# Four message-passing layers on a graph: all tiles of three sums from counts, none from gathered rows

## What was changed

`PICKS` and all that serves it goes: the picked lists and their loads, `near_rows` and its stores, the gathers, the onehots beside the turns, the picked product, and the small steps in the setup that place each list and see that it fits. All 14 tiles of a pair of blocks go through `product`. The rest of the kernel stays.

```diff
-PICKS, CHUNKS = (TB - 1, 2 * TB - 1), 19
-RUN = CHUNKS * P
-PICKED = [2 * TB * i + t for i in range(DITERS) for t in PICKS]
-DENSE = [t for t in range(2 * TB) if t not in PICKS]
-NP_PAIR, ND_PAIR = len(PICKS), len(DENSE)
+ND_PAIR = 2 * TB
...
         def counts_in(sp, k, each=None):
             def block_of(i, h):
-                for o, t in enumerate(DENSE):
-                    if t // TB != h:
-                        continue
-                    u, g = o % 2, ND_PAIR * i + o
+                for t in range(h * TB, (h + 1) * TB):
+                    u, g = t % 2, ND_PAIR * i + t
...
         def product(pe, k, i, t, to, of, end):
-            o = DENSE.index(t)
-            u, n = o % 2, ND_PAIR // 2 * (DITERS * k + i) + o // 2
+            u, n = t % 2, ND_PAIR // 2 * (DITERS * k + i) + t // 2
...
-        def picked_product(pe, k, i, r, to, end):
-            hold(pe, p_near[k].onehot, 2 * (NP_PAIR * i + r) + 2)
-            hold(pe, p_near[k].rows_in[r], 16 * CHUNKS * (i + 1))
-            for c in range(CHUNKS):
-                last = T.matmul(to, pick_oh[k][r][:, c, :], pick_rows[k][r][:, c, :], start=(c == 0 and end),
-                                stop=(c == CHUNKS - 1))
-            last.then_inc(p_near[k].summed, 1)
...
-        def picked_in(pool, k):
-            pool.wait_ge(g_tab, TABLED[k])
-            for i in range(DITERS):
-                for r in range(NP_PAIR):
-                    slot_free(pool, k, i, r)
-                    for c in range(CHUNKS):
-                        pool.indirect_dma_start(
-                            out=pick_rows[k][r][:, c, :], out_offset=None, in_=near_rows[k][:, :],
-                            in_offset=bass.IndirectOffsetOnAxis(ap=pick_src[:, NP_PAIR * i + r, c:c + 1], axis=0))\
-                            .then_inc(p_near[k].rows_in[r], 16)
...
                 for t in range(2 * TB):
                     hold(pe, h_red[k - 1], 2 * TB * i + t + 1)
...
-                    either_product(pe, k, i, t, to, parts[src], False)
+                    product(pe, k, i, t, to, parts[src], False)
...
-                act.dma_start(near_rows[0].rearrange("(t p) c -> p t c", p=P), rows2.rearrange("p t a f -> p t (a f)"))\
-                    .then_inc(g_tab, 16)
...
-            pe.wait_ge(b_find, 13)
-            T.matmul(bank[5][0:BATCHES, 0:P], found[:, 2, :], ident, start=True, stop=True).then_inc(g_fit, 1)
-            pe.wait_ge(g_fit, 3)
...
-            V.tensor_tensor(ok_i[:, :], chk[0:1, 1:2], chk_n[:, 1:2], ALU.mult).then_inc(s_ok_in, 1)
+            V.tensor_copy(ok_i[:, :], chk[0:1, 1:2]).then_inc(s_ok_in, 1)
```

More of the change, by code:

```diff
@@ L43 @@
 assert BEFORE % 2 == 0 and EARLY % 2 == 1 and BEFORE + EACH * (EARLY - 1) + EACH - 1 == GROUPS and NB == 2 * TB
-PICKS, CHUNKS = (TB - 1, 2 * TB - 1), 19
-RUN = CHUNKS * P
-PICKED = [2 * TB * i + t for i in range(DITERS) for t in PICKS]
-DENSE = [t for t in range(2 * TB) if t not in PICKS]
-NP_PAIR, ND_PAIR = len(PICKS), len(DENSE)
-assert ND_PAIR % 2 == 0
+ND_PAIR = 2 * TB
 PART_SCALE = 4096.0
@@ L89, in gnn_program @@
         counts = dram("counts", [NT, P, NT * P // 4])
-        near_rows = [nc.dram_tensor(f"near_rows{k}", [NP, 2 * H], f16, kind="Internal").ap() for k in range(3)]
         degree_row = dram("degree_row", [1, NP])
@@ L169, in gnn_program @@
         assert 2 * PW + 9 * P + 3 * P // 2 + P <= area.shape[1]
-        kept = sb("kept", [P, max(3 * P + PAIR, len(PICKED) * CHUNKS * 3 // 2 + 1) + P // 2])
+        kept = sb("kept", [P, 3 * P + PAIR])
         lkv_t = kept[:, 0:3 * P].bitcast(f16).rearrange("p (u q e) -> p u q e", u=2, q=3)
@@ L210, in onehots_of @@
             return t.bitcast(kind).rearrange("p (c w) -> p c w", w=W)
[L213 to L227, removed]
         near = flat_of(gath)[:, 0:2 * C * H].rearrange("p (s c f) -> p s c f", s=2, f=H)
@@ L284, in gnn_program @@
         p_hop = [Pass(f"hop{k}") for k in range(3)]
-        p_near = [p_conv2, p_hop[1], p_hop[2]]
-        g_list, g_tab, g_fit = sem("picked_lists"), sem("near_rows_stored"), sem("picked_lists_placed")
         s_ef = sems("edge_feat_in")
@@ L506, in halves, with turns @@
             return [t[lo:hi, h, j * HB:(j + 1) * HB] for j in range(2)]
-        def turns(eng, d, steps, place=lambda step: step, period=None, beside=()):
+        def turns(eng, d, steps, place=lambda step: step, period=None):
             period = period or d.steps
@@ L515, in turns @@
             late = [(place(step) + lag - period, 1, 1, step, work) for step, work in steps if place(step) + lag > period]
-            own = [(at, 2, 0, None, work) for at, work in beside]
             def run(i, parts):
                 for _, h, back, step, work in sorted(parts, key=lambda part: part[:2]):
-                    if step is None:
-                        work(i)
-                        continue
                     d.wait(eng, i - back, h, step)
@@ L531, in run @@
                         done(ins, d, h)
-            run(0, even + odd + own)
+            run(0, even + odd)
             with eng.Fori(1, DITERS) as i:
-                run(i, even + odd + late + own)
+                run(i, even + odd + late)
             run(DITERS, late)
@@ L896, in product @@
                 last.then_inc(h_mm[k], 1)
-        def picked_product(pe, k, i, r, to, end):
-            hold(pe, p_near[k].onehot, 2 * (NP_PAIR * i + r) + 2)
-            hold(pe, p_near[k].rows_in[r], 16 * CHUNKS * (i + 1))
-            for c in range(CHUNKS):
-                last = T.matmul(to, pick_oh[k][r][:, c, :], pick_rows[k][r][:, c, :], start=(c == 0 and end),
-                                stop=(c == CHUNKS - 1))
-            last.then_inc(p_near[k].summed, 1)
[L907 to L915, removed]
-        def picked_in(pool, k):
-            pool.wait_ge(g_tab, TABLED[k])
-            for i in range(DITERS):
-                for r in range(NP_PAIR):
-                    slot_free(pool, k, i, r)
-                    for c in range(CHUNKS):
-                        pool.indirect_dma_start(
-                            out=pick_rows[k][r][:, c, :], out_offset=None, in_=near_rows[k][:, :],
-                            in_offset=bass.IndirectOffsetOnAxis(ap=pick_src[:, NP_PAIR * i + r, c:c + 1], axis=0))\
-                            .then_inc(p_near[k].rows_in[r], 16)
[L928 to L938, removed]
         def times_counts(pe, k, src):
-            pe.sem_inc(p_near[k].summed, NP_PAIR)
             with pe.Fori(0, DITERS) as i:
@@ L957, in tile @@
                 u, at, b = t % 2, bass.ds(2 * TB * i + t, 1), 4 * (2 * TB * i + t)
[L958 to L961, removed]
+                hold(dve, h_mm[k], 2 * (ND_PAIR * i + t) + 6)
                 V.tensor_reduce(nod[:, u, 0, 0, :], bank[u][:, 0:2 * H].rearrange("p (a f) -> p f a", a=2),
@@ L978, in hop_dve @@
                 for t in range(2 * TB):
-                    if t % TB == 0:
-                        picked_onehot(dve, k, i, t // TB)
                     tile(i, t)
@@ L986, in gnn_program @@
         L2_STEPS = 15
[L987 to L992, removed]
         def l2_steps(eng, b, steps):
@@ L1027, in early_act @@
                     S.copy(tiles(parts_of(1, 0), j), nod[:, j % 2, 0, :, :]).then_inc(f_hi, 1)
[L1028 to L1033, removed]
         def part_product(pe, b, k, j, last_block=False):
@@ L1258, in _ @@
             with sp.If(ok > 0):
[L1259 to L1263, removed]
                 for u in range(2):
@@ L1362, in _ @@
             with pool.If(ok > 0):
-                pool.wait_ge(g_list, 32 * len(PICKED))
-                picked_in(pool, 0)
                 edges_to_sums_pool(pool, n_win, 1, 0, early=True)
-                for k in (1, 2):
-                    picked_in(pool, k)
             with pool.Else():
@@ L1509, in _ @@
             with act.If(ok > 0):
-                act.wait_ge(y_top, 9)
-                act.dma_start(near_rows[0].rearrange("(t p) c -> p t c", p=P), rows2.rearrange("p t a f -> p t (a f)"))\
-                    .then_inc(g_tab, 16)
                 turns(act, d_dense, [*ln_act(7), (14, keep_resid), (16, take_feat), (17, sta_to_root)],
@@ L1520, in _ @@
                 early_act(act, EARLY, EARLY, GROUPS)
[L1521 to L1524, removed]
                 turns(act, d_out, [(7, take_feat), *ln_act(10)], LAST_AT.get, DENSE_PERIOD)
@@ L1577, in _ @@
             T.matmul(bank[6][0:1, P:2 * P], chk[:, 1:2], ident, start=True, stop=True).then_inc(s_ok_in, 1)
-            pe.wait_ge(b_find, 13)
-            T.matmul(bank[5][0:BATCHES, 0:P], found[:, 2, :], ident, start=True, stop=True).then_inc(g_fit, 1)
-            pe.wait_ge(g_fit, 3)
-            for n in range(2):
-                for q in range(4):
-                    at = P + (4 * n + q) * BATCHES
-                    last = T.matmul(bank[5][0:1, at:at + BATCHES], found[0:BATCHES, n, q:q + 1],
-                                    ident[0:BATCHES, 0:BATCHES], start=True, stop=True)
```

(38 more changed lines are left out.)

## What the kernel has to compute

```python
def segment_sum_layers(x, src, dst, edge_attr, w):          # the reference, cut and renamed
    # layer 0: two SAGE convolutions with an MLP between
    mean = lambda h: segment_sum(h[src], dst) / maximum(deg, 1)
    h = relu(mean(x) @ Wl1.T + bl1 + x @ Wr1.T)
    h = relu(h @ W1.T + b1) @ W2.T + b2
    x = layernorm(x + mean(h) @ Wl2.T + bl2 + h @ Wr2.T)      # the second convolution
    # layer 1: msg = mlp([x[src], edge_attr]), summed by dst, then mlp([x, agg])
    x = layernorm(x + edge_mlp_layer(x))
    # layer 2: (x @ W + b)[src] * edge_weight, summed by dst
    x = layernorm(x + weighted_layer(x))
    # layer 3: three hops over the graph with self loops
    h = x
    for _ in range(3):
        h = segment_sum(dinv[src] * dinv[dst] * h[src], dst)
    return layernorm(x + h @ W + b)
```

## Where the time went without the edit

| | before |
|---|---|
| median of 3 runs | 7698.81 us |
| profiled execution, its own time | 7698.82 us |
| span in the profile | 7697.0 us |
| PE busy | 5017.7 us (65%) |
| DVE busy | 3073.1 us (40%) |
| ACT busy | 1301.7 us (17%) |
| POOL busy | 4415.4 us (57%) |
| PE, matmuls on counts (L893) | 491.8 + 473.6 us busy, 2 x 8232 instructions |
| POOL, gathers of picked rows (L923) | 849.6 us busy, 798 instructions |
| DMA | 1123.64 MB, mean 146 GB/s |

### Its profile

How to read it: one execution, slowest core, us unless ns; L and a number is a source line. 1 busy time by engine, 2 the same in 40 slices (tenths; PEclk the granted TensorE clock), 3 DMA queues, 4 the chain that set the end, 5 groups by cost and what they waited for, 6 DMA issues and landing times.

```text
span 7697.0 us, 158006 instructions
## 1 busy us (share of the span) xinstructions
PE 5017.7 (65%) x59671; PEld 4497.6 (58%) x59671; DVE 3073.1 (40%) x5287; ACT 1301.7 (17%) x1613; POOL 4415.4 (57%) x4341
## 2 busy tenths in 40 slices
PE   5999987994444444444466335565665665899998
PEld 5999967993222222222246235565565565899998
DVE  6999932222111111111168534444444443322122
ACT  3777740000000000000057400000000000000000
POOL 2111105545777777777767077777777775554653
PEclk9999988996666666666689667777777777999999
DMA  4444417884333333333367113343443444888887
GB/s 119 182 185 180 185 44 233 263 263 107 95 95 92 93 95 95 95 95 95 91 208 232 32 27 98 108 111 94 108 113 87 111 111 110 261 277 275 279 264 230
DMA packets 615331, 1123.64 MB, mean 146 GB/s; under 512 B 208798, under 2 KB 420768, under 8 KB 602032
## 3 DMA queue, kind: packets, MB, share of 16 engines
q1 hardware_dynamic: 226720, 727.38, 28.7%
q10 hardware_dynamic: 253712, 248.81, 10.0%
q0 software_dynamic: 134432, 140.53, 8.9%
HBM read 857.81 MB, written 258.51 MB: 145 GB/s over the span
## 4 chain that ended last, share of the span: by engine, by line
POOL 36%; PE 23%; issue 17%; DMA 3%; DVE 2%; ACT 2%; DVEq 1%; POOLq 0%; ACTq 0%; SPq 0%
POOL gath L391 36%; PE banks L893 18%; PE banks L1058 2%; DMA gath<-tab_l,idx 2%; DVE area L2036 1%; ACT gath L1487 1%; ACT banks L1484 1%; DMA near_rows<-wide 1%; PE banks L571 1%; PE banks L583 1%; PE banks L1664 1%; PE banks L1048 1%; PE banks L903 0%; POOL wide L923 0%; DVEq L2048 0%
## 5 line engine op out<-in xcount | busy, mean ns | idle before, releaser
L391 POOL DMA_INDIRECT gath<-tab_l,idx x3328 | 3148.6, 946 | 1293.5 <-issue 1095.2
L923 POOL DMA_INDIRECT wide<-near_rows,kept x798 | 849.6, 1065 | 1097.2 <-DMA near_rows<-wide 384.5
L1673 PE MATMUL banks<-area,ones 128*128 128x448 f32 (+1 forms) x1040 | 676.1, 822 | 1204.6 <-DVE area L1978 1204.4
L1058 PE MATMUL banks<-oneh,gath 128*64 128x128 f32 x3328 | 663.6, 390 | 922.7 <-DMA gath<-tab_l,idx 922.7
L1673 PEld LDWEIGHTS banks<-area,ones 128*128 128x128 f32 x1040 | 307.6, 311 | 1531.7 <-issue 1530.9
L1058 PEld LDWEIGHTS banks<-oneh,gath 128*64 128x64 f32 x3328 | 629.8, 211 | 946.7 <-DMA gath<-tab_l,idx 946.7
L1978 DVE TENSOR_TENSOR area<-gath,banks 128x448 f32<-128x448 f32 (+1 forms) x256 | 138.9, 584 | 1661.0 <-DMA gath<-tab_l,idx 1654.8
L856 ACT CAST wide<-banks 128x784 uint16<-128x784 f32 x784 | 651.6, 859 | 221.8 <-PE banks L813 221.8
L825 PE MATMUL banks<-feat,wide 128*128 128x129 f16 x9604 | 670.7, 220 | 0.3 <-ACT wide L856 0.3
L825 PEld LDWEIGHTS banks<-feat,wide 128*128 128x128 fp8e4 x9604 | 606.3, 97 | 0.5 <-issue 0.5
L1109 DVE TENSOR_SCALAR oneh<-banks,group_w 128x128 f32<-128x128 f32 x1664 | 542.1, 401 | 33.6 <-DVE group_w L1105 33.4
(11 more groups left out here) (274 smaller groups left out, 6978.3 us busy)
## 6 DMA issues: line engine op xcount, KB each, us to landing
gath<-counts SPq DMA_DIRECT2D x252, 784.0 KB
oneh<-counts SPq DMA_DIRECT2D x252, 784.0 KB
counts<-wide SPq DMA_DIRECT2D x98, 1568.0 KB, 5.2
gath<-counts ACTq DMA_DIRECT2D x98, 784.0 KB
area<-counts ACTq DMA_DIRECT2D x98, 784.0 KB
area<-edge_feat SPq DMA_DIRECT2D x128, 448.0 KB, 4.2
gath<-tab_l,idx POOLq DMA_INDIRECT x3328
edge_h<-area ACTq DMA_DIRECT2D x128, 416.0 KB, 5.1
```

Of the source, the lines that this page charges most:

```text
L391: pool.indirect_dma_start(out=to[:, h, c, 0:H], out_offset=None, in_=table[:, :], in_offset=bass.IndirectOffsetOnAxis(ap=idx[:, slot, c:c ...
L923: pool.indirect_dma_start(out=pick_rows[k][r][:, c, :], out_offset=None, in_=near_rows[k][:, :], in_offset=bass.IndirectOffsetOnAxis(ap=pi ...
L1058: last = T.matmul(window[h][0:H, :], near[:, h, c, :], oneh[:, h, c, :], start=(c == 0), stop=(c == C - 1))
L1673: ins = T.matmul(bank[n][:, 0:(hi - lo) * H], ones[:, :], src[:, lo:hi, :].rearrange("p c f -> p (c f)"), start=first and lo == 0, stop=la ...
```

## Measured

Change in run time: +2.1%.

The kernel after takes 7866.7 us, the median of 8 runs (7862.01 to 7876.92), against 7703.04 us before in the same comparison (8 runs, 7696.91 to 7715.72). The ratio is 1.0211, with a 95% interval of 1.02 to 1.0223. The forecast was 7854 us, 7825 to 7885.

The account below looks back on a forecast made before the run. TensorE, taking tiles in order, was held to bound the passes: 7698.8 us before, plus 185 for 42 longer tiles, minus 27 for the first wait, minus 3 for list steps, gave 7854 us, range 7825 to 7885.

Parts of the forecast that it names:

- What bounds the passes: Second convolution and second hop: TensorE sets the pace, busy 490 of 508 and 496 of 517 us; DMA at 0.82 and 0.87.
- 5.47 us a tile: Three passes: a tile summed from counts takes 5.47 us for 98 matmuls, against 1.06 us for 19 from gathered rows.
- The way to a faster kernel that the prediction named: Count tiles: gathers and stores hold each back; without them 4.8 us, 197 us back, 7657 us; chance of faster 0.02.
- The work taken away: Picked tiles: GpSimd's 19 gathers each and VectorE's onehots run beside TensorE, so removing them is mostly off the path.
- The one wait: Start of second convolution: first picked product waited 26.7 us for gathered rows, behind the near-rows store; that wait goes.
- The 3 us for the steps that place the lists: Before the counts are built: removing small steps that place the lists gives back 3 us, an estimate.
- no new wait: Loads of counts: a sixth more, each arriving within 5.5 us, no wait; slipping 0.1 us a tile would give near 7883 us.

## Review

### Why the prediction was right

**What bounds the passes.** The prediction said that TensorE, taking the tiles in order, sets the pace, and not the loads of counts. That held, and it is the main cause of the slowdown: the kernel went from 7703.0 to 7866.7 us because 42 tiles that took 19 matmuls, 1.06 us each, now take 98, 5.47 us each, 42 x 4.41 = 185 us on the path. With the 42 additional loads left out and the matmuls kept, the kernel took 7863.6 us, as long as with them. With the loads kept and 19 matmuls in those tiles it took 7700.6 us. The missing 19 us of the 185 are idle time that the short tiles brought: 31 us of waits and gaps, most of them waits of about 1 us for the tile behind a short one, since its load had only 3.8 us of lead for 4.66 us, less 14 us by which the loop restarts became shorter.

**5.47 us a tile.** The prediction took this from tiles with the gathers beside them, and expected it to stay without them. It did: 5.47 us in every undisturbed tile of the three passes after. It is 55.8 ns for each of the 98 matmuls of 128 columns, at a granted clock of 1.00 in such a stretch, the 2.4 GHz level. By the rule in the Trainium skill, TensorE: Matmul & The Clock Gate, section "Wait — 56ns, not 53.3ns?", matmuls back to back start 128 columns / 2.4 GHz plus about 2.5 ns apart once the clock is up, 55.8 ns; the trace agrees. The way to a faster kernel that the prediction named (4.8 us a tile without the gathers) did not open: with the gathers gone no tile became shorter.

**The work taken away.** GpSimd's busy time fell from 4415.4 to 3567.9 us and VectorE's from 3073.1 to 2920.8 us, and the prediction called nearly all of that off the path. It was: in the three passes of the kernel before, TensorE's idle time apart from the loop restarts and one wait of 26.7 us is 4.4 us, so there was hardly a wait that gathers and onehots could have caused. With no gathers and no onehots, but with 19 matmuls in those tiles and no load for them, the kernel took 7698.1 us, where the kernel before took 7701.9 us. That total is weaker evidence, as it gave back the 26.7 us and took on 38 us of idle time behind the short tiles and the restarts.

**The one wait.** The prediction gave 27 us back for the first picked product of the second convolution, which had waited 26.7 us for its gathered rows. In the kernel before, leaving out these first gathers alone saved 26.4 us (7675.5 against 7701.9 us), and after the change the pass starts with ten tiles in an unbroken row, so the term is shown.

**The small terms.** The 3 us for the steps that place the lists were 1.6 us: the first product of the second convolution starts at 1178.58 us instead of 1180.16 us. What the prediction had not in its sum lies between the tiles and behind the restarts. TensorE stands still each time one of the three loops over pairs of blocks starts over. The idle times there, five in the second convolution, six in the second hop and five in the third, add up to 53.1 us before and 63.7 us after, partly offset by 3.0 against 0.3 us of small gaps within the tile behind. The wait for the first counts of the third hop went from 0.74 to 2.40 us; "no new wait" was off by that. By pass the expected +61.7 - 26.7 = +35.0, +61.7 and +61.7 us were +40.7, +59.1 and +70.4 us.

Much of the unevenness is TensorE's clock. The granted clock, as a mean over the second hop, went from 0.96 to 0.97, and over the third hop from 0.99 to 0.97. The time that matmuls took beyond 55.8 ns from start to start, with idle time left out, went from 39.6 to 41.7 us in the second convolution, from 20.6 to 16.1 us in the second hop and from 36.6 to 42.8 us in the third, 3.8 us more in all. With these terms the difference of the two spans, 170.4 us, is accounted for to within 2 us.

The sum was 12.7 us under the measured time, and inside the range. Of these, 4.2 us are the kernel before, at 7703.0 us beside the kernel after and at 7698.8 us in the prediction; the change itself was forecast as 155 us and measured as 163.7 us between the medians and 170.4 us between the two profiled spans. The loop restarts, 10.6 us, are the largest term that was missing. The prediction put their growth at nothing without a reason, and its range was wide enough to hold them.

### What to carry to other kernels

Price a tile by the engine that takes the tiles in order, and only by it: 850 us of gathers on an engine with time to spare were worth keeping to save TensorE 79 matmuls of 55.8 ns in each of 42 tiles. A row of even durations with no idle time between them, the same with and without other traffic (here 5.47 us), says that removing the traffic will bring nothing. When work in such a row is shortened, look at how much lead the double buffer gave the next load: here a tile of 1.1 us left 3.8 us for a load of 4.66 us.

### What the runs showed that was not expected

**A loop's restart costs TensorE 2.8 to 4.7 us, and more with the longer body.** The mean idle time at the restarts of the second hop was 3.26 us before and 3.95 us after; in the second convolution 3.37 and 4.23 us. In every kernel with 19 matmuls in the last tile of the body the mean of a pass is 2.91 to 3.37 us, with the load of that tile or without, and with 98 matmuls 3.76 to 4.83 us, also with the load or without. So it follows the matmuls and not the load. The seventh tile of the body changed together with the last, so the runs do not tell which of the two it is. The lines of the first restart of the second hop, before:

```profile
6670.32 1.22 PE L903 MATMUL banks<-wide 128*128 128x128 f16 x19
6674.80 0.29 PE L946 MATMUL banks<-feat,ident_h 128*128 x1 [3.25 <-issue]
6675.06 8.17 PE L893 MATMUL banks<-feat,gath 128*128 128x128 f16 x98
```

And after:

```profile
6715.47 5.63 PE L859 MATMUL banks<-feat,oneh 128*128 128x128 f16 x98
6724.92 0.29 PE L869 MATMUL banks<-feat,ident_h 128*128 x1 [3.82 <-issue]
6725.20 6.86 PE L859 MATMUL banks<-feat,gath 128*128 128x128 f16 x98
```

Nothing that the profile shows releases TensorE there. The packets of the instruction queue (q8, 16384 bytes each) in the same traces do bear on it. In each of the 16 restarts before and the 16 after, such a packet starts between 0.06 us ahead of the end of the last matmul and 1.45 us behind it, and TensorE's first matmul comes 1.63 to 1.94 us after it has landed. On the mean it starts 0.2 us behind the last matmul before the change and 1.15 us behind it after, takes 1.3 and 1.0 us, and is followed by 1.8 us in both. In these numbers the longer restart is the packet's later start. The Trainium skill, Runtime: NRT & Kernel Launch, section "Instruction fetch mechanics", says that a taken branch to a target outside the window of loaded instructions must fetch it before execution goes on. The packet in every restart is in line with that. No run here changed the fetch, so it is not shown as the cause, and why it starts later in the body with 98 matmuls in every tile stays open.

**The first tile behind a restart is slow, by a varying amount.** It takes 8.17 us before and 6.86 us after in the lines above, where an undisturbed tile shows 5.63 us, and the granted clock says why. Windows of TensorE behind that restart, before:

```profile
6675.00:6677.30 2.30, 2.30 (x23) 2.27 (x23) 2.30 (x1) 0.00 (x0) 2.00 (x1) 0.50 0.57 126
6677.30:6680.00 2.70, 2.70 (x28) 2.67 (x26) 0.90 (x2) 0.00 (x0) 2.11 (x2) 0.50 0.10 18
6680.00:6683.00 3.00, 3.00 (x53) 3.00 (x51) 0.00 (x0) 0.00 (x0) 2.37 (x3) 0.94 0.50 85
```

And after:

```profile
6725.00:6727.30 2.30, 2.30 (x22) 2.15 (x23) 0.00 (x0) 0.00 (x0) 0.00 (x0) 0.50 0.05 18
6727.30:6729.00 1.70, 1.70 (x29) 1.70 (x28) 0.00 (x0) 0.00 (x0) 0.00 (x0) 0.85 0.00 0
6729.00:6732.00 3.00, 3.00 (x57) 3.00 (x55) 0.00 (x0) 0.00 (x0) 0.00 (x0) 1.00 0.49 100
```

After 3.25 and 3.82 us without work the clock is at its lower level, 1.2 GHz. It stays there for 5.6 us of the tile before the change and for 2.9 us after it. Over the whole second hop matmuls slower than 55.8 ns cost 20.6 us before and 16.1 us after. This gave the hop 4.5 us back and is the main reason that it ended 2.6 us under the 61.7 us of its tiles.

The third hop went the other way. Before the change two of its five restarts, with 2.77 and 3.12 us without work, left the clock at its upper level, 2.4 GHz; after the change, with 3.55 to 4.05 us, none did. Windows right behind both of these restarts before, and behind one after:

```profile
7361.00:7363.00 2.00, 1.93 (x32) 1.82 (x33) 1.94 (x1) 0.00 (x0) 2.00 (x1) 1.00 0.07 19
7604.00:7606.00 2.00, 2.00 (x36) 1.83 (x33) 1.75 (x2) 0.00 (x0) 2.00 (x1) 1.00 0.02 4
...
7490.00:7492.00 2.00, 1.99 (x19) 1.83 (x19) 0.00 (x0) 0.00 (x0) 0.00 (x0) 0.50 0.08 27
```

The length of the idle time alone does not tell which it will be: in the second hop before, the clock was at 0.50 behind 2.96 us without work.
